# Scores and value products step by step instead of in pairs, with a shorter lag and fewer buffers

## What was changed

The lag goes from 4 steps to 3, and the places for `pb` and `vs` from 6 to 4 (`pb` from 12 buffers to 8). TensorE takes one step at a time: score, product of the step three before, mixed work. In the list of mixed work the values go from step 8 to 6, and projections 5, 6 and 7 from steps 10, 11 and 13 to steps 11, 13 and 15. The two waits that name these steps follow. The other engines' code is the same text, but follows `LAG`, `SLOTS` and `MIXED`.

```diff
-        LAG = 4
-        SLOTS = 6
+        LAG = 3
+        SLOTS = 4
         PB = 2 * SLOTS
...
-        MIXED = {1: (PROJ, 0), 3: (PROJ, 1), 4: (TURN, 0), 5: (PROJ, 2), 7: (PROJ, 3), 8: (VAL, 0), 9: (PROJ, 4),
-                 10: (PROJ, 5), 11: (PROJ, 6), 12: (TURN, 1), 13: (PROJ, 7)}
+        MIXED = {1: (PROJ, 0), 3: (PROJ, 1), 4: (TURN, 0), 5: (PROJ, 2), 6: (VAL, 0), 7: (PROJ, 3), 9: (PROJ, 4),
+                 11: (PROJ, 5), 12: (TURN, 1), 13: (PROJ, 6), 15: (PROJ, 7)}
...
-        values_in = lambda bt: 1 if bt == 0 else use_no[bt - 1, 8] + 1
-        pairs_in = lambda bt: FIRST_USES if bt == 0 else use_no[bt - 1, 13] + 1
+        values_in = lambda bt: 1 if bt == 0 else use_no[bt - 1, 6] + 1
+        pairs_in = lambda bt: FIRST_USES if bt == 0 else use_no[bt - 1, 15] + 1
...
-            def mixed(bt, i):
-                if (bt, i) in use_no:
-                    u = use_no[bt, i]
-                    what, num = MIXED[i]
-                    pe.wait_ge(mb_free, u)
-                    if what == PROJ:
-                        project(mixed_bank(u), num, bt + 1)
-                    elif what == VAL:
-                        v_part(mixed_bank(u), bt + 1)
-                    else:
-                        turn_heads(mixed_bank(u), bt * 2 - 1 + num)
-
             def body(bt, kind, last):
-                for i in range(0, IT, 2):
+                for i in range(IT):
                     k = bt * IT + i
                     score(k)
-                    score(k + 1)
-                    mixed(bt, i)
                     if k >= LAG:
                         value(k - LAG)
-                        value(k + 1 - LAG)
-                    mixed(bt, i + 1)
+                    if (bt, i) in use_no:
+                        u = use_no[bt, i]
+                        what, num = MIXED[i]
+                        pe.wait_ge(mb_free, u)
+                        if what == PROJ:
+                            project(mixed_bank(u), num, bt + 1)
+                        elif what == VAL:
+                            v_part(mixed_bank(u), bt + 1)
+                        else:
+                            turn_heads(mixed_bank(u), bt * 2 - 1 + num)
```

## What the kernel has to compute

```python
x = L0_attn_x                       # (8, 512, 128), float32
xn = _layernorm(x, axis=-1)
x = x + _L0_attn_ref(xn, ...) * _silu(_L0_ffn_ref(xn, ...))
xn = _layernorm(x, axis=-1)

def _L1_attn_ref(x, Mq, Mk, Mv):    # HEADS = 8, K_SIZE = 64
    B, C, _ = x.shape
    H, K = (HEADS, K_SIZE)
    V = Mv.shape[1] // H
    q = (x @ Mq).reshape(B, H, C, K)
    k = (x @ Mk).reshape(B, H, C, K)
    v = (x @ Mv).reshape(B, H, C, V)
    scores = jnp.einsum('bhqk,bhck->bhqc', q, k).reshape(B * H, C, C)
    att = jax.nn.softmax(scores / jnp.sqrt(jnp.float32(K)), axis=1)
    att4 = att.reshape(B, C, H, C)
    out = jnp.einsum('bqhc,bhcd->bqhd', att4, v)
    return out.reshape(B, C, H * V)

x = x + _L1_attn_ref(xn, ...) * _silu(_L1_ffn_ref(xn, ...))   # ffn: top-1 of 8 experts
```

## Where the time went without the edit

| | before |
|---|---|
| median of 3 runs | 831.66 us (831.56 to 834.21) |
| profiled execution, its own time | 831.56 us, span 829.8 us |
| busy: PE, VectorE, ScalarE, GpSimd | 89%, 70%, 47%, 29% |
| PE busy, 430 to 490 us (batches 0 and 1) | 53.0 of 60 us |
| GpSimd busy, same stretch | 43.8 of 60 us |
| PE busy, 600 to 690 us (batches 2 and 3, and the start of 4) | 86.1 of 90 us |
| PE busy, 690 to 780 us | 83.4 of 90 us |
| PE, VectorE, ScalarE busy, 720 to 750 us | 27.1, 23.8, 20.8 of 30 us |
| granted TensorE clock, 600 to 810 us | 1.00 |

### Its profile

How to read it: one execution, slowest core, us unless ns; L and a number is a source line. 1 busy time by engine, 2 the same in 40 slices (tenths; PEclk the granted TensorE clock), 3 DMA queues, 4 the chain that set the end, 5 groups by cost and what they waited for, 6 DMA issues and landing times. The chain is left out here.

```text
span 829.8 us, 19914 instructions
## 1 busy us (share of the span) xinstructions
PE 734.9 (89%) x6611; PEld 505.6 (61%) x6612; DVE 580.8 (70%) x1486; ACT 393.5 (47%) x1000; POOL 238.3 (29%) x364
## 2 busy tenths in 40 slices
PE   5989899999999999992788879999999999989983
PEld 3766677888788788782334436666754544444441
DVE  5888864678778778776588663333378888878872
ACT  2332314444344344340056554444466676767782
POOL 7455200000000000000058820000022246767683
PEclk9999999999999999997799999999999999999996
DMA  8700000000000000000501101111100001100110
GB/s 261 210 0 0 1 1 1 1 2 0 0 0 0 0 0 0 0 0 0 149 24 43 40 11 43 50 48 50 42 9 2 2 12 28 30 27 27 28 45 20
DMA packets 34272, 25.04 MB, mean 30 GB/s; under 512 B 3303, under 2 KB 30626, under 8 KB 34210
## 3 DMA queue, kind: packets, MB, share of 16 engines
q1 hardware_dynamic: 31256, 19.48, 8.1%
q0 software_dynamic: 2048, 4.20, 1.7%
q10 hardware_dynamic: 906, 0.55, 0.2%
HBM read 14.91 MB, written 9.31 MB: 29 GB/s over the span
## 5 line engine op out<-in xcount | busy, mean ns | idle before, releaser
L1452 ACT ACTIVATE pb<-bank,nmx 128x512 f32<-128x512 f32 x256 | 172.9, 684 | 81.0 <-DVE nmx L1585 77.4
L1585 DVE TENSOR_REDUCE nmx<-bank 128x2 f32<-128x1024 f32 x128 | 155.5, 1218 | 11.2 <-PE bank L1334 8.6
L853 ACT ACTIVATE hid<-bank,cols 128x512 f32<-128x512 f32 x128 | 87.8, 687 | 123.6 <-PE bank L766 123.5
L1255 POOL TENSOR_TENSOR vs<-vt,rz 128x256 f32<-128x256 f32 x128 | 78.5, 615 | 232.9 <-DVE rz L1561 211.0
L1334 PE MATMUL bank<-qk 64*128 64x512 f32 x512 | 130.0, 620 | 10.1 <-ACT pb L1452 7.9
L782 PEld LDWEIGHTS bank<-w_e,hid 128*128 128x128 f32 x768 | 98.1, 191 | 8.2 <-DVE acc L1000 1.7
L782 PE MATMUL bank<-w_e,hid 128*128 128x128 f32 x768 | 100.1, 275 | 0.0
L728 POOL TENSOR_TENSOR r<-ve,half_neg 128x4 f32<-128x4 f32 x8 | 8.1, 1011 | 274.0 <-DVE ve L927 274.0
L1334 PEld LDWEIGHTS bank<-qk 64*128 64x128 f32 x512 | 42.9, 185 | 67.3 <-issue 41.0
L1319 PE MATMUL bank<-pb,vs 128*32 128x128 f32 x2048 | 71.9, 278 | 8.8 <-POOL vs L1255 8.6
L1319 PEld LDWEIGHTS bank<-pb,vs 128*32 128x32 f32 x2048 | 52.6, 110 | 41.8 <-POOL vs L1255 27.6
(11 more groups left out here) (225 smaller groups left out, 1236.0 us busy)
## 6 DMA issues: line engine op xcount, KB each, us to landing
x_sorted<-zero SPq DMA_DIRECT2D x1, 2496.0 KB, 12.5
xn_all<-x_sorted SPq DMA_DIRECT2D x39, 64.0 KB, 1.8
y_sorted<-xn_all SPq DMA_DIRECT2D x39, 64.0 KB, 1.6
x_all<-in_L_attn_x_dram SPq DMA_DIRECT2D x8, 256.0 KB, 6.5
w<-in_L_ffn_W_dram SPq DMA_DIRECT2D x1, 2048.0 KB
out_dram<-xn_all SPq DMA_DIRECT2D x8, 256.0 KB
w_u<-in_L_ffn_ew_dram SPq DMA_DIRECT2D x1, 768.0 KB
w_e<-in_L_ffn_ew_dram SPq DMA_DIRECT2D x1, 768.0 KB
```

Of the source, the lines that this page charges most:

```text
L853: act.activation(hid[n % NU][:, :], psum[n % NU][:, :], ACT.Gelu, bias=col((ROW_AB1 if n < AC else ROW_EB1 - AC) + n), scale=1.0).then_inc ...
L1255: pool.tensor_tensor(vs[s][:, :, :], vt[bt % 2][:, n // 2 % TT, :, :].rearrange("p j d -> p (j d)") .unsqueeze(1).broadcast_to([P, 2, D]), ...
L1452: act.activation(pb[s + ab][:, :], psum[score_banks(k) + ab], ACT.Exp, bias=nmx[:, s + ab:s + ab + 1], scale=1.0, accum_out=zz[:, s + ab:s ...
L1585: dve.tensor_reduce(nmx[:, s:s + 2], banks[:, score_banks(k):score_banks(k) + 2, :], AX.X, ALU.max, negate=True).then_inc(n_mx, 1)
```

## Measured

Change in run time: +0.72%.

| | before | after |
|---|---|---|
| median of 5 runs | 832.93 us | 839.74 us (837.84 to 840.28) |
| ratio to before | 1 | 1.0072, 95% interval 1.0045 to 1.0098 |
| profiled execution, its own time | 831.56 us | 837.39 us, span 835.7 us |
| first score to first expert transpose (batches 0 and 1) | 76.6 us | 79.0 us |
| first expert transpose to first score of batch 2 | 108.6 us | 106.4 us |

The profiled executions are 5.8 us apart, the medians 6.8 us. The profiled execution of the kernel after is also 2.35 us faster than its median, so the stages do not add up to the whole loss.

What follows compares the result with a forecast made beforehand. In the second layer's attention TensorE sets the pace, busy 195.9 of 210 us. From 831.7 us, 12.5 us of added switches less 9 us of removed waits were summed to about 834.5 us, range 825 to 845 us.

Steps and rivals of the forecast that it cites:

- the switches: On TensorE, each of 64 split pairs pays another 0.3 us; 12 to 13 us over five full batches behind the expert blocks.
- the waits that the new list removes: TensorE behind the expert blocks: 9 of 14 us of waits gone, for exponentials, the values' bank and others.
- about 1.4 us of slack behind its scaled values: Second layer's attention: with the shorter lag a product keeps about 1.4 us behind its scaled values, expected to suffice mostly.
- the switches of the first two batches: Batches 0 and 1, where GpSimd sets much of the pace: most of the switch cost taken as hidden.
- 0.20 us for leaving the scores: On TensorE, going from scores to the product that follows costs about 0.20 us, read from the block starts.
- 0.12 us for entering them: On TensorE, going from products to scores costs about 0.12 us: products last 1.01 us before scores, 0.89 before a projection.
- a filler for an empty step: Steps 14, 15 and 0 held no mixed work and a score waited 0.98 us; the last projection moves into step 15.
- strongest way to the other side: Switches cost only 0.1 us a pair, 4 us in all; evener load removes nearly all waits: about 823 us; faster 0.29.

## Review

### Why the prediction was right on the outcome, and where its sum was wrong

The prediction said slower, 834.5 us with a range of 825 to 845 us, that is 0.3% over its base of 831.66 us. Measured were 839.74 us and 0.72%. The side was right, but the sum was 3 to 4 us short (2.8 us forecast over its base; measured 6 us by the ratio and 6.8 us by the medians), and two costs in it were missing. Its sum as written, 831.7 + 12.5 - 9, is also 835.2 and not 834.5.

That the side came out right was in part luck. With lag 4 and six places put back, the changed kernel holds just the two terms that the prediction added up, the switches and the waits that the new list removes, and it took 0.9997 of the time before: no change. The kernel became slower because each product now follows its scores by three steps instead of four: with the lag and its buffers put back it took 833.29 us instead of 839.74 us. For the shorter lag the prediction had no term.

**The main cause: the shorter lag, for the most part in batches 0 and 1, where GpSimd scatters rows.** The prediction gave the product about 1.4 us of slack behind its scaled values, "which I expect to suffice mostly". This step failed. (That the switches of the first two batches would be mostly hidden there came true: with the new list, lag 4 and six places they take 74.7 us up to the experts in pairs and 75.6 us in steps.) With lag 4 and six places put back in the changed kernel it took 0.9997 of the time before instead of 1.0072: 6 us less, the largest gain of any part that was put back. With six places alone and lag 3 it stayed slow, at 1.0050, so at least most of it, 4.4 us, is the lag. With lag 3 and four places kept, but the scatters spread out, it was 1.0001. In batch 0 GpSimd works without a pause at 2.45 us a step, while TensorE needs 2.2 us. A score and product loop that asks one step sooner runs into its results: it is 2.1 us behind the loop with lag 4 by step 7, and 3.4 us at the end of batch 1. It also waits 2.3 us for a copy at the end of batch 0 and then runs 3.4 us at half clock, but without either, with the last projection one step earlier, the stretch from the first score to the experts was still 78.4 us (two copies inside batch 1 start 1.5 and 1.1 us late there instead). In the changed kernel it was 79.0 us, and 75.6 us with lag 4 or 75.3 us with thinner scatters. These traced 3.4 to 3.7 us are more than half, not all, of the 6 us; where the rest lies the traces do not show clearly. Thinner scatters also left the whole attention and the experts at full clock, and they were not tried with lag 4. A stretch that another engine sets does not hide a change that moves that engine's result closer to its use.

Against the kernel before, the traces put 2.5 us of loss in batches 0 and 1, 2.2 us of gain in the experts (less half clock) and 4.6 us of loss in batches 2 to 4, from the order and the last projection's place. Those 4.6 us are lost with lag 4 and six places as well, but there batches 0 and 1 take 1.0 us less than before, the experts 0.9 and the batches from 5 on 1.6 us less, which pays for nearly all of them.

**The price of the switches: right for each piece, but partly paid back in waits.** The prediction read 0.20 us for leaving the scores and 0.12 us for entering them from the starts of the blocks, about 0.3 us for each pair that is split. The trace after shows just these: 1.06 us for every lone score, 0.57 against 0.46 us for a product ahead of a score and ahead of a projection. The Trainium skill, in "TensorEngine Tiling (Array Packing)", Key Properties, says that changing the tiling mode drains TensorE; the scores are 64 x 128 tiles and the products 128 x 32, and the trace agrees in that each way costs time, 0.3 us there and back. The prediction's 12.5 us over five batches are 2.5 us a batch. Under the new list of mixed work, pairs took 35.55 us a batch with 2.3 us of waits in it, and single steps 36.67 us with 1.1 us of waits: the switches cost 2.3 us, as forecast, and the steps save 1.2 us of waits, so that 1.1 us a batch are left, and 5 us in all (0.9937 against 0.9997). With only the order changed the kernel was 1.1 us slower than before (1.0013).

**The waits that go: right kinds, one new kind missed.** The prediction took 9 of 14 us of TensorE's waits behind the expert blocks as gone. The waits for exponentials fell from 6.5 to 2.1 us, those for the values' bank from 4.0 to 0.9 us, those for the turned heads' copy (2.8 us) went: 10.3 us. All waits there fell by 5.6 us only, from 18.4 to 12.8 us, as those for the scaled values grew by 1.4 us and a new kind came. The last projection, moved to step 15, stands directly ahead of the next batch's first score, which needs its copy: 0.91 us a batch, 3.6 us in all. The prediction counted the move only as a filler for an empty step. With that projection in step 14 batches 2 to 4 lasted 35.7 instead of 36.67 us, and the kernel was 4.5 us faster (1.0018 of before). This is the second term that was missing, and nearly as large as the lag.

**The prediction's strongest way to the other side, a faster kernel,** was that the evener list removes nearly all waits, down to 823 us. A part of it exists: the new list alone, in pairs, with lag 4 and six places, took 828.54 us, 0.9937 of the time before. In the change as made, the order took these 5 us back, and the lag with the places put 6 us on top.

The three parts do not simply add up: the order costs 1 us with the old list and 5 us with the new one. The difference lies mainly in batches 4 to 6. With the old list they take 35.8, 37.1 and 36.9 us in pairs and 35.8, 36.7 and 36.7 us in steps; with the new list 35.6, 36.2 and 36.2 us in pairs already, and 36.67 us each in steps. What the order gains there with the old list, the new list has gained without it. Nor are the costs of the lag and of the last projection's place separate: putting back either one takes away most of the loss (6 and 4.5 us), and no run put back both.

### What to carry to other kernels

Price a software pipeline's lag in its worst stretch, not in its mean one: list for each stage how long each helper engine takes for a step there, and keep a lead where one takes longer than the engine that sets the pace. Where a loop's last piece of background work makes the operand of the next round's first instruction, leave a step between them. On TensorE, keep instructions of one tile shape together, but price a split by the waits that it removes too.

### What the runs showed of the hardware that was not expected

**VectorE's copies start late when they meet GpSimd's scatters; its maxima do not.** The start of each projection's copy was compared with the end of what it depends on (the last matmul of the projection, and VectorE's own instruction before). In the changed kernel 11 copies became ready while an indirect DMA was being issued: they started 0.68 us late on average, up to 1.5 us; the other 53 0.05 us. In the kernel before it was 0.42 us for 16 and 0.0 us for 48. The maxima, which also read PSUM but write only two columns, showed no such delay: 31 of them became ready in the same way in the changed kernel, and started 0.02 us late on average. In batches 0 and 1 seven copies were at least 0.5 us late in the changed kernel, and none with lag 4 and six places. The kernel with only the order changed, with lag 4 too, has two. So small shifts decide whether the copies meet the scatters. The wait is not for the indirect DMA alone: the copy that was ready at 455.97 us started at 457.48 us, just as the scaling behind the scatter ended (457.50). Three of the seven became ready while GpSimd was scaling, and started within 0.05 us of that scaling's end (one scaling lasts from 451.97 to 452.59 us, the copy starts at 452.56). The Trainium skill, in "SBUF — State Buffer", Who interferes with whom, has VectorE and GpSimd share one pair of ports under a lock that is held for a whole instruction, and counts reductions among what never contends. The maxima agree with that. The same section also says that a VectorE instruction with at most one input in SBUF does not contend, outside the modes that use both ports. These copies read PSUM, not SBUF, and started up to 1.5 us late all the same; whichever mode they ran in, this lock or something else held them. No run tested which, as none replaced GpSimd's scatters by another queue's.

**A half clock can come after TensorE has resumed.** In both kernels that waited 2.3 us ahead of batch 1, the clock was full in the wait and until 0.6 to 1.5 us into the work behind it, and half for the next 3.4 us, though TensorE was busy all that time. The length of one wait does not decide it: in the kernel before, TensorE waited 2.41 us until 799.4 us and the clock stayed full until 815.5 us, and with lag 4 and six places it fell to half at 494.9 us, behind waits of only 1.57 us (until 492.55) and 0.72 us (until 493.57).

**What went with a stretch of half clock.** The expert blocks, the same code in all eight kernels, took 106.3 and 106.4 us in the two without any, 107.7 and 107.8 us in the two with 3.4 us of it, and 108.6 to 108.8 us in the four with 6.8 us.
